# The scratch row of maxima in the second attention: stored partition-first, read with a step, first rows ahead of the values

### What is the reference?

```python
xkv = x @ Wqkv                              # then rotary on xq and xk
scores = jnp.einsum('bqhd,bkhd->bhqk', xq, xk) * HEAD_DIM ** -0.5
probs = jax.nn.softmax(scores + causal, axis=-1)
attn = jnp.einsum('bhqk,bkhd->bqhd', probs, xv).reshape(B, S, q_size)
return attn @ Wo
```

### What does the change do?

The scratch row is laid out as chunk, partition, tile instead of tile, partition, so that the store writes 128 runs of four floats where it wrote 512 single floats. The load to all partitions stays one run of 2 KB for each. The subtraction reads the row with a step of four floats, in four rounds. In the start of the stage, the rows of chunks 0 and 1 are sent ahead of the second head's queries, and that of chunk 0 ahead of the values.

```diff
-        row = m.sb("row", [P, T])
+        row = m.sb("row", [P, CHUNKS, P, CT])
...
             def spread_row(h, c):
-                at = slice(c * CHUNK, (c + 1) * CHUNK)
                 sp.wait_ge(mx_ready, h * CHUNKS + c + 1)
-                sp.dma_start(a["row_scr"][h:h + 1, at].rearrange("o (t p) -> p (o t)", p=P),
-                             mx[:, CT * c:CT * c + CT], allow_slow_non_contiguous=True).then_inc(row_out, 16)
+                sp.dma_start(a["row_scr"][h, c, :, :], mx[:, CT * c:CT * c + CT]).then_inc(row_out, 16)
                 sp.wait_ge(row_out, 16 * (h * CHUNKS + c + 1))
-                sp.dma_start(row[:, at], bcast(a["row_scr"][h:h + 1, at], [P, CHUNK])).then_inc(row_in[c], 16)
+                sp.dma_start(row[:, c, :, :].rearrange("k p t -> k (p t)"),
+                             bcast(a["row_scr"][h:h + 1, c, :, :].rearrange("o p t -> o (p t)"), [P, CHUNK])) \
+                  .then_inc(row_in[c], 16)
...
+            spread_row(0, 0)
+            load_v(0)
+            spread_row(0, 1)
             load_q(1)
-            load_v(0)
-            for c in range(CHUNKS):
+            for c in range(2, CHUNKS):
                 spread_row(0, c)
...
                     ins = dve.tensor_tensor(
-                        shift[:, u % 2, s, off:CHUNK], score_ps[:, u % 2, s, off:CHUNK],
-                        bcast(row[:, c * CHUNK + off:(c + 1) * CHUNK].rearrange("p (o t) -> p o t", o=1),
-                              [P, s.stop - s.start, CHUNK - off]), ALU.add)
+                        shift[:, u % 2, s, off:CHUNK].rearrange("k s (t p) -> k s t p", p=P),
+                        score_ps[:, u % 2, s, off:CHUNK].rearrange("k s (t p) -> k s t p", p=P),
+                        bcast(row[:, c, :, off // P:CT].rearrange("k (o p) t -> k o t p", o=1),
+                              [P, s.stop - s.start, CT - off // P, P]), ALU.add)
```

More of the change, by code:

```diff
@@ L1875, in program @@
     a["v1_scr"] = nc.dram_tensor("v1_scr", (TILES, P, 2, G1 * D1), F16, kind="Internal").ap()
-    a["row_scr"] = nc.dram_tensor("row_scr", (H1, T), F32, kind="Internal").ap()
+    a["row_scr"] = nc.dram_tensor("row_scr", (H1, CHUNKS, P, CT), F32, kind="Internal").ap()
     a["attT_scr"] = nc.dram_tensor("attT_scr", (CHUNKS, D1, H1, 2, CHUNK), F16, kind="Internal").ap()
```

### What does the profiler show before the change?

The page is one execution under the profiler, slowest core; times in us unless marked ns, Lnnn a source line. Parts: engine busy times, 40 slices in busy tenths (PEclk is TensorE's granted clock), DMA queues, the critical chain, the costliest instruction groups (busy, mean ns, idle before and its releaser), DMA issues. The chain is left out here.

```text
span 2300.9 us, 45222 instructions
## 1 busy us (share of the span) xinstructions
PE 2004.9 (87%) x17600; PEld 1242.3 (54%) x17600; DVE 1645.3 (72%) x3200; ACT 1139.7 (50%) x1674; POOL 912.7 (40%) x788
## 2 busy tenths in 40 slices
PE   4669999999469979984999999999889999979898
PEld 3323333334445544442666666666566666668565
DVE  6569999884775668884887877787778787511665
ACT  1315666686425323332666666666556666710332
POOL 0000000000205426651677767677667677720122
PEclk8659999999769979996999999999999999989899
DMA  1240000000220015454433343335333333452000
GB/s 49 50 65 1 2 1 2 1 2 8 68 92 1 1 24 144 130 149 97 85 75 75 75 111 75 73 70 103 74 66 71 69 74 58 78 206 110 1 19 19
DMA packets 208003, 142.36 MB, mean 62 GB/s; under 512 B 129196, under 2 KB 181820, under 8 KB 202944
## 3 DMA queue, kind: packets, MB, share of 16 engines
q1 hardware_dynamic: 207808, 139.68, 25.1%
HBM read 76.06 MB, written 46.53 MB: 53 GB/s over the span
## 5 line engine op out<-in xcount | busy, mean ns | idle before, releaser
L1631 POOL TENSOR_TENSOR attn_low<-attn_prob,attn_high 128x1024 f16<-128x1024 f32 (+2 forms) x448 | 604.5, 1369 | 312.6 <-ACT attn_prob L1718 260.9
L1718 ACT ACTIVATE attn_high<-attn_shift 128x1024 f16<-128x1024 f32 (+2 forms) x448 | 320.9, 716 | 369.0 <-DVE attn_shift L1678 365.4
L1652 DVE TENSOR_REDUCE attn_part<-attn_max_ps 128x1 f32<-128x512 f32 (+3 forms) x640 | 383.6, 605 | 155.2 <-PE attn_max_ps L1736 107.6
L1778 PE MATMUL attn_o_ps<-attn_v,attn_high 128*128 128x129 f16 x2176 | 390.6, 220 | 22.8 <-DVE attn_att L1665 13.8
L1678 DVE TENSOR_TENSOR attn_shift<-attn_score_ps,attn_row 128x1024 f32<-128x1024 f32 (+2 forms) x448 | 347.3, 799 | 84.9 <-DMA attn_row<-row_scr 62.3
L816 DVE TENSOR_REDUCE attn_part<-attn_ring_ps 128x1 f32<-128x512 f32 (+3 forms) x640 | 349.1, 603 | 66.8 <-PE attn_ring_ps L891 54.4
L1779 PE MATMUL attn_o_ps<-attn_v,attn_high 128*128 128x128 f16 x2176 | 390.8, 221 | 0.0
L1780 PE MATMUL attn_o_ps<-attn_v,attn_low 128*128 128x129 f16 x2176 | 389.9, 219 | 0.2 <-issue 0.2
L878 ACT ACTIVATE attn_prob<-attn_score_ps 128x1024 f32<-128x1024 f32 (+3 forms) x320 | 269.5, 897 | 125.0 <-PE attn_score_ps L936 68.6
L1718 ACT ACTIVATE attn_prob<-attn_shift 128x1024 f32<-128x1024 f32 (+2 forms) x448 | 315.9, 705 | 0.0
L1736 PE MATMUL attn_max_ps<-attn_kk,attn_q 128*128 128x512 f16 (+3 forms) x640 | 225.6, 354 | 66.9 <-DVE attn_part L1652 52.8
(11 more groups left out here) (210 smaller groups left out, 3161.8 us busy)
## 6 DMA issues: line engine op xcount, KB each, us to landing
qk_scr<-qkv_qk SPq DMA_DIRECT2D x80, 256.0 KB, 2.8
attn_row<-row_scr SPq DMA_DIRECT2D x64, 256.0 KB, 4.8
attT_scr<-attn_attT SPq DMA_DIRECT2D x64, 256.0 KB, 5.1
wo_attT<-attT_scr SPq DMA_DIRECT2D x16, 1024.0 KB, 8.2
attn_q<-qk_scr SPq DMA_DIRECT2D x15, 1024.0 KB, 10.5
v_scr<-qkv_v SPq DMA_DIRECT2D x16, 256.0 KB, 3.2
attn_v<-v_scr SPq DMA_DIRECT2D x8, 512.0 KB, 10.8
a_qs<-q_scr SPq DMA_DIRECT2D x12, 256.0 KB, 9.1
```

The source lines that it names most:

```text
L1631: ins = pool.tensor_tensor(low[:, u % plan.RING, s, off:CHUNK], prob[:, u % 2, s, off:CHUNK], high[:, u % plan.RING, s, off:CHUNK], ALU.su ...
L1652: dve.tensor_reduce(part[:, qt, kc:kc + 1], max_ps[:, n % 2, 0:w], AX.X, ALU.max).then_inc(max_used, 1)
L1718: ins = act.activation(out, shift[:, u % 2, s, off:CHUNK], ACT.Exp, scale=SCALE)
L1778: pe.matmul(o_ps[:, t, 0:VO], ph, vh, start=start, stop=False, skip_group_check=True)
```

### How long did it take before?

| what | value |
|---|---|
| time, median of 3 runs (lowest to highest) | 2294.68 us (2290.73 to 2297.39) |
| the profiled execution: its time, its span | 2302.79 us, 2300.9 us |
| PE, DVE, ACT, POOL busy, share of the span | 87%, 72%, 50%, 40% |
| first and last subtraction of the second attention start at | 1069.4, 2021.1 us |
| window 1240 to 1300 us: PE, DVE, POOL busy | 58.28, 48.67, 43.82 us |
| granted clock in windows 1060 to 1120, 1240 to 1300 us | 0.86, 1.00 |
| load of the row: 64 of them, issue to landing min, median, max | 3.5, 4.8, 8.3 us |
| SP's wait for the store of the row, whole kernel | 563.4 us in 56 waits |

### What happened to the run time?

New time over old: 1.0202, so slower.

The changed kernel takes 2345.3 us (median of 4 runs, 2340.55 to 2345.55) where the kernel before takes 2296.03 in the same comparison: a ratio of 1.0202, 95% interval 1.0159 to 1.0245. It is slower by about 49 us. The two profiled spans, 2300.9 and 2343.5 us, differ by 42.6 us, and the second attention holds all of that.

What follows compares the result with a forecast made beforehand. PE was taken to bound the second attention, with gain only from its stalls. From 2294.7 us, less 31 for late rows, plus 12 for the step and 2 for the start: about 2278 us, between 2252 and 2400.

Steps and rivals of the forecast that it cites:

- late rows: Second attention: with faster stores SP no longer falls behind, so most of PE's 31 us behind DVE's reductions is gained.
- the start gains next to nothing: Start of second attention: row first, but PE waits for second head's queries; scores near 1070 us, 0 to 5 us lost.
- the price of the read: DVE's subtraction, second attention: 16-byte step costs half a nanosecond an element, about 9 us a head, mostly hidden, 12 us lost.
- The way to the other side: Second attention: step halves DVE's rate, 18 us more a head, DVE bounds, kernel near 2415 us; slower given 0.39.

### Why was the prediction wrong, point by point?

The prediction was 2278 us, 0.50 for faster; measured were 2345.3 us against 2296.03, a ratio of 1.0202 (1.0159 to 1.0245). **The main cause: the subtraction reads its row with a step of 16 bytes, and that makes VectorE's 1024-element subtraction take 2.03 us instead of 1.22, which turns VectorE into the engine that sets the time of every head (busy 57.4 us of 60 in the middle of the stage, 48.7 before).** With the row read as it lies, and all else of the change in place, the 1024-element subtraction took 1.222 us again and the kernel 2257.87 us, 0.9564 of the kernel before beside it.

The sum can be put together from the traces, by the time from the first subtraction of the second attention to its last:

| store | step | us | us, all three on one chip |
|---|---|---|---|
| single floats | none (the kernel before) | 951.7 | 958.2 |
| runs of 16 bytes | none | 908.0 | 908.0 |
| runs of 16 bytes | 16 bytes (the changed kernel) | 994.7 | 993.9 |

In the first column of times the faster store gains 43.7 us and the step costs 86.7; its middle row was measured apart from the two others, where the kernel before took 2360 us. On the one chip that ran all three (the middle one with the old order of loads in the start), the store gains 50.2 us and the step costs 85.9.

- That late rows make PE stand, and that a store in a quarter of the runs would end this, was right. SP's wait for a store fell from 10.1 to 2.3 us, and no wait for a row was left. The size was low: 31 us were forecast, read from PE's own waits, and the stage became 43.7 us shorter, 50.2 on the one chip that ran all three. Both come close to what VectorE had waited for rows in the two traces of the kernel before, 43.7 and 50.7 us.
- That the start gains next to nothing was right, with its reason (0 to 5 us lost were forecast). The row came back 11 us sooner, but PE waited 14.0 us for the second head's queries, now issued behind the values and two round trips. The first subtraction began at 1070.0 instead of 1069.4 us, or 0.8 us sooner if counted from the stage's first load. What it hid: with the fast store and the old order the start took 20.8 us instead of 30.3, so the new order cost the 9 us that the store alone would have gained there.
- The step of the prediction that failed is the price of the read: "half a nanosecond an element ... mostly hidden in DVE's idle time, with perhaps 12 us of the kernel lost". Both halves failed. The half nanosecond came from a reduction of 16 elements that lasted 8 ns more than its longer forms led one to expect; the subtraction paid 0.79 ns an element, for 17,408 elements a head 13.7 us by the group and not 9. And idle time could be filled only in part. With the fast store and no step VectorE was busy 739.7 us of the stage's 908.0; with the step 939.0 of 994.7. So the step put 199 us of work (the 219 us by the group, less what neighbouring instructions now overlap) beside 168 us of idle time, and 56 us stayed idle, 29 of them in waits for PE's maxima and 19 for its scores: 113 us were hidden, and 87 us lengthened the stage, where 12 were forecast. In the kernel before, with its slow store, the step by itself did cost 12 us (2372.16 us beside 2360.07), but the forecast of 12 meets that by luck: its price of an element was too low, and it counted on idle time of which the faster store removes a part.
- The way to the other side that it named, a rate halved by the step, had the right mechanism with too large a price: 18 us of work more a head and about 2415 us were forecast, 13.7 us a head and 2345 us measured.

The price in its place was measured for a step that takes each element from other 16 bytes. With a step of 8 bytes, again in four rounds, the subtraction took 1.223 us: no cost at all.

How much the change loses depends on the kernel before. Run again, the changed kernel took 2343.92 us, nearly as in the first comparison, but the kernel before 2307.06, a ratio of 1.0158. On another chip than that the kernel before took 2360.07 us; the changed kernel was not run there, and if it took its 2345 us there too (an estimate from the two comparisons), it would be a little the faster one.

### What carries over to other kernels?

A layout that makes a transfer cheap can make an engine's read dear; price the read per element over all instructions, from a row of the same size and not from one of 16 elements. Before moving a transfer ahead of another, look for what waits on the one that is moved back: here the first scores needed the queries of the next head. And an engine that is some 80% busy in a chain of hand-overs has less room than its idle time shows: here 113 us of 168 could be filled.

### What did the runs show of the hardware that was not expected?

A VectorE subtraction of 1024 elements, one float32 operand of which is read from SBUF, takes the same with a step of 8 bytes in that operand as with none (1223 and 1222 ns), and 1.66 times as long with a step of 16 bytes (2027 ns), not twice. In one instance each, the third of the stage, a store of 512 single floats took 9.2 us from its issue to the next command where one of 128 runs of 16 bytes took 1.4, for the same 2 KB. And the kernel before, with 64 such stores in a chain, took 2296, 2307 and 2360 us on three occasions, while the changed one, bound by VectorE, took 2345 and 2344 on two of them; the reason for the first spread was not found.
